# One maximum instruction with two results for pairs of score blocks in neighbouring PSUM banks

## The chip, the cores and the metric

The kernel runs on the 8 cores of one Trainium2 chip. A pair of cores shares one of four batch entries, and each core of a pair owns every second token as its queries; the cores do not talk to each other. The metric is the device time of the slowest core in microseconds. Inside a core, TensorE (PE, with its weight loads as PEld) multiplies, VectorE (DVE) and ScalarE (ACT) read what PE left in PSUM, GpSimd (POOL) works on SBUF, and SyncE (SP) issues the DMAs. PSUM has 8 banks; one bank holds 128 x 512 float32 here.

## What is computed

A transformer block on x of 4 x 2048 x 256: attention with a relative position bias and 16 heads of 16 channels, and a feed-forward layer with binarized weights, both on the normalised x, both added to x. What matters here is the softmax:

```python
energy = jnp.einsum('bhqd,bhkd->bhqk', q, k)
energy = energy + bias[None]
att = jax.nn.softmax(energy / (scaling * temp), axis=-1)
out = jnp.einsum('bhqk,bhkd->bhqd', att, v)
```

The softmax needs, for each query, the largest of its 2048 scores before the exponentials are taken.

## The kernel before, in words

A core has 1024 queries and 2048 keys for each of 16 heads. The work goes in 32 rounds: round h is head h // 2 with one half (512) of the queries. Each round does the scores twice.

The first time is for the maximum. The round's 512 queries x 2048 keys are cut into 16 blocks of 128 queries x 512 keys. In this document they are block 0 to block 15 of their round; in the code a block is a unit u, and its number is u % 16. `max_unit` (L506) makes one block by one matmul into one of three PSUM banks, 0, 1, 2 (`MAX_BANKS`), in turn. `reduce_unit` on DVE (L925) takes the maximum of each row of the block into one column of `peaks`. Where a block lies near the diagonal (blocks 8 to 11 of the first half of a head's queries, that is of the even rounds) the bias varies, and L922 adds it before the maximum; these are the biased blocks, and the rounds that have them are called biased rounds here, the others plain. Units 2k and 2k + 1 are a pair: the same queries, two chunks of keys, held in the two row halves of the stacks.

The second time is for the exponentials, one and a half rounds later: `scores` (L527) makes the transposed scores, two tiles of 128 keys into two banks of a ring, ACT takes the exponentials of both at once (L724), and `times_v` (L550) multiplies four tiles by v, one matmul call for each tile; a call shows as two entries in the trace, so such a run of four calls is 8 entries there.

Between the two lies the peak of a round: `take_peak` (L930) reduces the 16 columns to 4, POOL splits it (L1143), PE turns it (`turn_peak`, L567, after block 4 of the next round), DVE copies it (L937) and SP stores it into the query stack, where the exponentials' scores subtract it. The weighted sums of a finished round are added up by `sum_att` (L560, between blocks 0 and 1 of a later round) and divided on DVE (`divide`, L947 and L949).

The blocks, the turned peaks, the sums and the results of the feed-forward layer take the three banks in turn by one running number, the place: bank = place % 3. DVE counts `unit_done` up as it is done with places in order, PE counts `unit_ready` up as it fills them. PE may fill a place when the one three places earlier is done:

```python
def max_slot(place):
    at_least(pe, unit_done, place - 2)
    return MAX_BANKS[place % 3]
```

The order on every engine is written by `schedule()` as one list of steps with made-up times, sorted; each engine walks it and does its own steps. In it a pair's two blocks stand 0.5 apart, the exponentials' scores come after every second block (the odd one), and a `times_v` run comes after every fourth block, between the two blocks of a pair: behind blocks 0, 4, 8 and 12. So PE's order is, from block 12 on: block 12, `times_v`, block 13, scores, block 14, block 15, scores, block 0 of the next round, `times_v`, the sums, block 1, scores.

Of the kernel before, what the change touches and what calls it, by code (L numbers as in the profile page):

```python
# [10 lines left out]
ALU = mybir.AluOpType  # L11
ACT = mybir.ActivationFunctionType
AX = mybir.AxisListType
# [18 lines left out]
QCHUNKS = OWN // CHUNK  # L32
# [28 lines left out]
ROUNDS = HEADS * QCHUNKS  # L61
UNITS = CHUNKS * TPC
# [4 lines left out]
MAX_BANKS = (0, 1, 2)  # L67
# [89 lines left out]
MAX_DONE = {a[1]: a[0] + 1 for k, a in STEPS if k == "max"}  # L157
# [7 lines left out]
def unit_of(u):  # L165

    return u // UNITS, u % UNITS // (2 * TPC), u % (2 * TPC) // 2, u % 2


def at_least(engine, sem, value):  # L170
# [5 lines left out]
def build(nc, x, wq, bq, wk, bk, wv, bv, wp, bp, tab, temperature, w1t, b1, w2t, b2, out):  # L176
    with ExitStack() as ctx:
        def sb(name, shape, dt=F32):
            return ctx.enter_context(nc.sbuf_tensor(name, shape, dt))

        def sem(name):
            return ctx.enter_context(nc.semaphore(name))
# [37 lines left out]
        peaks = sb("peaks", [P, 2, TPC, CHUNKS])  # L220
# [54 lines left out]
        ps = ctx.enter_context(nc.psum_tensor("ps", [P, 8, CHUNK], F32))  # L275
# [22 lines left out]
        unit_ready, unit_done = sem("unit_ready"), sem("unit_done")  # L298
# [23 lines left out]
        def head_round(h):  # L322
            return h // QCHUNKS, h % QCHUNKS
# [115 lines left out]
        def _(pe):  # L439
# [53 lines left out]
            def max_unit(place, u):  # L493

                h, pair, s, half = unit_of(u)
                n, c = head_round(h)
                if n == 0:

                    needs = {(0, 0): 0, (0, 1): 1, (1, 0): 2}.get((c, pair))
                    if needs is not None and s == half == 0:  # L500
                        pe.wait_ge(first_loaded[needs], 16 * FIRST_LOADS[needs])
                elif u % (QCHUNKS * UNITS) == 0:
                    pe.wait_ge(stack_loaded[n % SLOTS], 16 * STACK_LOADS * ((n - 1) // SLOTS + 1))
                queries = slice((TPC * c + s) * P, (TPC * c + s + 1) * P)
                rows = slice(HALF * half, HALF * half + SROWS)
                pe.matmul(ps[:, max_slot(place), :], q_stack[rows, n % SLOTS, queries],  # L506
                          k_stack[rows, n % SLOTS, pair * CHUNK:(pair + 1) * CHUNK],
                          start=True, stop=True).then_inc(unit_ready, 1)
# [293 lines left out]
        def _(dve):  # L802
# [107 lines left out]
            def reduce_unit(place, u):  # L910
                h, pair, s, half = unit_of(u)
                n, c = head_round(h)
                dve.wait_ge(unit_ready, place + 1)
                src = ps[:, MAX_BANKS[place % 3], :]
                into = peaks[:, h % 2, s, 2 * pair + half:2 * pair + half + 1]
                if c == 0 and s < 2 and pair == 1:

                    dve.wait_ge(bias_loaded[n % 2], 16 * (n // 2 + 1))
                    top = P * s + CHUNK - 1
                    stop = top - CHUNK  # L920
                    near = bias_max[:, n % 2, half, top:(stop if stop >= 0 else None):-1]
                    dve.tensor_tensor_reduce(out=src, in0=src, in1=near, scale=1.0, scalar=-3.0e38,  # L922
                                             op0=ALU.add, op1=ALU.max, accum_out=into).then_inc(unit_done, 1)
                else:
                    dve.tensor_reduce(into, src, AX.X, ALU.max).then_inc(unit_done, 1)  # L925
# [90 lines left out]
            for kind, args in STEPS:  # L1016
                if kind == "max":
                    reduce_unit(*args)
                elif kind == "split_w":
                    split_w(*args)  # L1020
                elif kind == "peak":
                    take_peak(*args)
                elif kind == "turn":
                    take_turned(*args)
                elif kind == "sum":
                    divide(*args)
                elif kind == "scales":
                    hidden_scales()
                elif kind == "y":
                    take_y(*args)  # L1030
                elif kind == "o_turn":
                    take_o(*args)
                elif kind == "project" and args[-1] == KT - 1:
                    take_projected(*args[:-1])
# [205 lines left out]
```

## Time and profile before

| | us |
|---|---|
| median of 3 runs | 474.81 |
| lowest and highest of them | 473.87, 475.31 |
| profiled execution: span of its slowest core (core 4) | 472.9 |
| spans of all cores in it | 468.9 to 472.9 |
| busy in that span: PE, DVE, ACT, POOL | 434.2, 380.7, 352.6, 202.0 |

The span is from the first to the last instruction of the slowest core, so the start and the end of the execution lie outside it; the median stands 1.9 us above it. A busy time is the union of an engine's instructions. Instructions of PE overlap one another, and so do those of DVE by a little: a DVE instruction's record begins before the one ahead of it has ended. So two starts tell more than a duration where instructions follow each other closely.

### The profile page before, as it was taken

To read this page: it belongs to the slowest core of one execution; us is meant where nothing else is said; L and a number is where in the kernel's file an instruction comes from. 1 tells how busy PE (TensorE), PEld (TensorE's weight loads), DVE (VectorE), ACT (ScalarE), POOL (GpSimd) and SP (SyncE) were. 2 spreads that over 40 slices of the span, in tenths; PEclk is the share of its full clock that TensorE was granted. 3 is DMA by queue.
4 is the path that set the end of the run, shared out by engine and by line. 5 is a ranking of instruction groups with operands and counts; after the bars stand their busy time and mean duration, and the time that the engine had idled before them with its cause. 6 is when DMAs were issued, how large, how long until landed. Compare 5 with 4: busy or idle time off the path is not lost.

```text
span 472.9 us, 8367 instructions; the slowest of 8 cores (468.9 to 472.9 us)
## 1 busy us (share of the span) xinstructions
PE 434.2 (92%) x2924; PEld 138.6 (29%) x2924; DVE 380.7 (80%) x818; ACT 352.6 (75%) x377; POOL 202.0 (43%) x288
## 2 busy tenths in 40 slices
PE   0387998999999999999999999999999999999996
PEld 0233642222223222253223222222222222223534
DVE  1976868999996987958996978999999999999123
ACT  3466667878788889846788889878878787878480
POOL 8148166222222594846222684852222222223252
PEclk9998998999999999999999999999999999999999
DMA  6913423231314122140313131232231413100002
GB/s 174 271 36 86 73 44 71 78 79 34 90 23 91 24 68 45 35 78 2 91 31 83 23 89 25 36 78 44 70 72 41 90 26 90 23 2 1 2 1 89
DMA packets 26777, 28.51 MB, mean 60 GB/s; under 512 B 5376, under 2 KB 19456, under 8 KB 26736
## 3 DMA queue, kind: packets, MB, share of 16 engines
q1 hardware_dynamic: 26736, 27.99, 26.7%
q8 instruction: 23, 0.38, 0.3%
q14 instruction: 18, 0.15, 0.1%
HBM read 20.36 MB, written 1.20 MB: 46 GB/s over the span
## 4 chain that ended last, share of the span: by engine, by line
PE 53%; DVE 38%; issue 4%; ACT 3%; DMA 2%; SPq 1%; ACTq 0%
DVE peaks L925 32%; PE ps L550 14%; PE ps L506 13%; PE ps L527 6%; PE ps L462 4%; PE ps L534 3%; PE ps L484 3%; PE ps L600 2%; DMA bqk_col<-in_bk 2%; PE ps L620 2%; PE ps L589 2%; PE ps L601 1%; PE ps L590 1%; ACT exps L724 1%; PE ps L560 1%
## 5 line engine op out<-in xcount | busy, mean ns | idle before, releaser
L724 ACT ACTIVATE exps<-ps,exp_scale 128x1024 f32<-128x1024 f32 x256 | 272.4, 1112 | 69.8 <-PE ps L527 47.9
L925 DVE TENSOR_REDUCE peaks<-ps 128x1 f32<-128x512 f32 x448 | 281.9, 680 | 23.1 <-PE ps L506 21.9
L506 PE MATMUL ps<-k_stack,q_stack 48*128 48x512 f16 x512 | 164.9, 386 | 6.6 <-DVE peaks L925 3.2
L527 PE MATMUL ps<-q_stack,k_stack 50*128 50x512 f16 x512 | 147.7, 382 | 2.0 <-ACT q_part L695 0.7
L550 PE MATMUL ps<-exps,v_ones 128*32 128x512 f32 x1024 | 136.4, 605 | 0.0
L1143 POOL TENSOR_SCALAR peak_rest<-peak 128x4 f32<-128x4 f32 x32 | 7.1, 222 | 205.0 <-DVE peak L930 205.0
L506 PEld LDWEIGHTS ps<-k_stack,q_stack 48*128 48x128 f16 x512 | 41.3, 93 | 170.9 <-DVE peaks L925 137.6
L922 DVE CUSTOM_DVE_ANT_0 ps<-ps,bias_max 128x512 f32<-128x512 f32 x64 | 43.5, 702 | 19.5 <-PE ps L506 19.5
L1117 POOL TENSOR_TENSOR early<-early 128x512 f16<-128x512 f32 x32 | 37.1, 1159 | 2.5
L1048 POOL TENSOR_TENSOR early<-early,zero_col 128x512 f16<-128x512 f32 x32 | 33.3, 1039 | 11.4 <-DVE x_in L949 7.7
L527 PEld LDWEIGHTS ps<-q_stack,k_stack 50*128 50x128 f16 x512 | 30.5, 94 | 17.3 <-ACT exps L724 6.3
L550 PEld LDWEIGHTS ps<-exps,v_ones 128*32 128x32 f32 x1024 | 20.1, 108 | 29.8 <-issue 29.8
L731 ACT ACTIVATE early<-ps 128x512 f32<-128x512 f32 x32 | 19.2, 600 | 3.5 <-PE ps L550 3.5
L534 PE MATMUL ps<-bias_exp,flip 128*128 128x128 f16 (+1 forms) x128 | 21.7, 251 | 0.0
L446 PE MATMUL ps<-ident,early 128*128 128x128 f32 x32 | 6.0, 351 | 14.8 <-ACT early L677 14.8
L1153 POOL TENSOR_TENSOR hid_parts<-early,hid_parts 128x512 f16<-128x512 f32 x16 | 18.5, 1155 | 1.3
L1098 POOL TENSOR_TENSOR k_part<-qk_val,k_part 128x512 f16<-128x512 f32 x8 | 9.7, 1217 | 19.2 <-DVE k_part L841 17.4
L1048 POOL TENSOR_TENSOR hid_parts<-early,zero_col 128x512 f16<-128x512 f32 x16 | 16.6, 1039 | 1.3
L1151 POOL TENSOR_TENSOR early<-early,hid_inverse 128x512 f32<-128x512 f32 x16 | 16.6, 1039 | 0.0
L560 PEld LDWEIGHTS ps<-fold,early 128*128 128x128 f16 x256 | 8.5, 96 | 26.1 <-DVE peaks L925 24.3
L600 PE MATMUL ps<-sign,hid_parts 128*128 128x256 bf16 x64 | 14.5, 273 | 0.7 <-issue 0.6
L601 PE MATMUL ps<-sign,hid_parts 128*128 128x256 bf16 x64 | 14.4, 273 | 0.0
(136 smaller groups left out, 389.1 us busy)
## 6 DMA issues: line engine op xcount, KB each, us to landing
bias_max<-bias_dram SPq DMA_DIRECT2D x16, 640.0 KB, 4.7
bias_exp<-bias_dram SPq DMA_DIRECT2D x16, 256.0 KB, 4.2
x_in<-in_x SPq DMA_DIRECT2D x4, 512.0 KB, 9.7
q_stack<-q_part SPq DMA_DIRECT2D x30, 64.0 KB, 2.3
k_stack<-k_part SPq DMA_DIRECT2D x30, 64.0 KB, 2.3
k_stack<-k_part SPq DMA_DIRECT2D x34, 32.0 KB, 2.0
q_stack<-q_part SPq DMA_DIRECT2D x34, 32.0 KB, 2.0
hid_parts<-in_w1t SPq DMA_DIRECT2D x1, 1024.0 KB, 7.0
```

The costliest lines, as they stand in the source:

```text
L506: pe.matmul(ps[:, max_slot(place), :], q_stack[rows, n % SLOTS, queries], k_stack[rows, n % SLOTS, pair * CHUNK:(pair + 1) * CHUNK], start ...
L527: last = pe.matmul(ps[:, bank + b, :], k_stack[rows, n % SLOTS, i * P:(i + 1) * P], q_stack[rows, n % SLOTS, c * CHUNK:(c + 1) * CHUNK], s ...
L534: last = pe.matmul(ps[:, bank + b, 0:width], flip16[:, :], bias_exp[:, n % 2, 2 * half + part, 2 * P - width:2 * P], start=False, stop=par ...
L550: last = pe.matmul(ps[g * VCOLS:(g + 1) * VCOLS, ATT_BANK, :], v_ones[:, key_tile, n, :], exps[:, tile % RING, :], start=quad == 0, stop=q ...
L600: pe.matmul(dst, hid_high[:, m, cols], sign2[:, m, :], start=m == 0, stop=False)
L601: last = pe.matmul(dst, hid_low[:, m, cols], sign2[:, m, :], start=False, stop=m == HT - 1)
L724: act.activation(exps[:, at:at + len(tiles), :], ps[:, bank:bank + len(tiles), :], ACT.Exp, scale=exp_scale[:, 0:1]).then_inc(ring_taken, 1)
L731: act.activation(att, ps[:, ATT_BANK, :], ACT.Copy).then_inc(att_copied, 1)
L922: dve.tensor_tensor_reduce(out=src, in0=src, in1=near, scale=1.0, scalar=-3.0e38, op0=ALU.add, op1=ALU.max, accum_out=into).then_inc(unit_ ...
L925: dve.tensor_reduce(into, src, AX.X, ALU.max).then_inc(unit_done, 1)
L1048: return pool.tensor_tensor(to, what, zero_col[:, 0:1].to_broadcast([P, what.shape[1]]), ALU.add)
L1117: pool.tensor_tensor(att_parts[:, 1, :], att, att_parts[:, 0, :], ALU.subtract).then_inc(att_split, 1)
```

## The change

A pair of neighbouring units whose places follow each other and whose first bank is 0 or 1 (so that the second bank lies right behind) gets one `tensor_reduce` over 128 x 2 x 512 with two results, where neither is biased and the pair before it was not merged. It waits until both blocks are ready and counts both done at its end. PE's, ACT's, POOL's and SP's instructions and their order stay as they are.

```diff
+def merged_pairs():
+
+    pairs = set()
+    for u in range(0, UNITS * ROUNDS, 2):
+        h, pair, s, _ = unit_of(u)
+        biased = h % QCHUNKS == 0 and s < 2 and pair == 1
+        in_line = MAX_DONE[u + 1] == MAX_DONE[u] + 1 and MAX_DONE[u] % 3
+        if in_line and not biased and u - 2 not in pairs:
+            pairs.add(u)
+    return pairs
+
+
+MERGED = merged_pairs()
...
             def reduce_unit(place, u):
                 h, pair, s, half = unit_of(u)
                 n, c = head_round(h)
+                if u - u % 2 in MERGED:
+                    if half == 0:
+                        dve.wait_ge(unit_ready, place + 2)
+                        bank = MAX_BANKS[place % 3]
+                        dve.tensor_reduce(peaks[:, h % 2, s, 2 * pair:2 * pair + 2], ps[:, bank:bank + 2, :], AX.X,
+                                          ALU.max).then_inc(unit_done, 2)
+                    return
                 dve.wait_ge(unit_ready, place + 1)
```

The rule picks 76 of 256 pairs. Worked out from the list of steps, 25 of them are blocks 12 and 13, which have a `times_v` run between them on PE (rounds 2, 4, 6, 8, 10 and 12 to 31); 2 have a late projection between them (round 1: blocks 8 and 9, and 14 and 15); 49 have nothing between them, mostly blocks 6 and 7, and blocks 2 and 3 or 10 and 11 of the rounds up to 12.

DVE's order in a plain round of the second half, from the copy of the turned peak (behind block 4) to the division in the next round, before:

```order
L937 CAST peak_rows<-ps 8x128 [waits peak_loaded0,unit_ready]
L925 TENSOR_REDUCE peaks<-ps 128x1 [waits unit_ready] x11
L930 TENSOR_REDUCE peak<-peaks 128x4 [waits peak_split,unit_done]
L925 TENSOR_REDUCE peaks<-ps 128x1 [waits unit_ready]
L947 RECIPROCAL rden<-ps 128x4 [waits unit_done,unit_ready]
```

and with the change, where L947 is the single maximum and L932 the one with two results:

```order
L959 CAST peak_rows<-ps 8x128 [waits peak_loaded0,unit_ready]
L947 TENSOR_REDUCE peaks<-ps 128x1 [waits unit_ready]
L932 TENSOR_REDUCE peaks<-ps 128x2 [waits unit_ready]
L947 TENSOR_REDUCE peaks<-ps 128x1 [waits unit_ready] x4
L932 TENSOR_REDUCE peaks<-ps 128x2 [waits unit_ready]
L947 TENSOR_REDUCE peaks<-ps 128x1 [waits unit_ready] x2
L952 TENSOR_REDUCE peak<-peaks 128x4 [waits peak_split,unit_done]
```

Of the eleven single maxima (blocks 5 to 15) four became two: blocks 6 and 7, and blocks 12 and 13.

PE's order from block 12 to block 1 of the next round, which is the same in both kernels (L506 a score block, L550 `times_v`, L527 the exponentials' scores, L560 the sums):

```order
L506 MATMUL ps<-k_stack,q_stack 128x512 [waits unit_done]
L550 MATMUL ps<-exps,v_ones 32x512 [waits ring_taken]
L550 MATMUL ps<-exps,v_ones 32x512 x3
L506 MATMUL ps<-k_stack,q_stack 128x512 [waits unit_done]
L527 MATMUL ps<-q_stack,k_stack 128x512 [waits peak_loaded1,ring_taken]
L527 MATMUL ps<-q_stack,k_stack 128x512
L506 MATMUL ps<-k_stack,q_stack 128x512 [waits unit_done] x2
L527 MATMUL ps<-q_stack,k_stack 128x512 [waits ring_taken]
L527 MATMUL ps<-q_stack,k_stack 128x512
L506 MATMUL ps<-k_stack,q_stack 128x512 [waits unit_done]
L560 MATMUL ps<-fold,early 128x32 [waits att_split,unit_done]
```

The first row is block 12 and the fourth block 13. Block 15, the second of the x2, fills the bank of block 12; the next L506, block 0 of the next round, fills that of block 13. Nothing moved here: what moved is when `unit_done` lets these two go. Between that block 0 and the sums stands one more `times_v` run, which reads as the one above and is left out.

## Rows read from the trace of the kernel before

**Rows 1.** The page: busy time by engine, and the chain that ended last.

```profile
PE 434.2 (92%) x2924; PEld 138.6 (29%) x2924; DVE 380.7 (80%) x818; ACT 352.6 (75%) x377; POOL 202.0 (43%) x288
...
PE 53%; DVE 38%; issue 4%; ACT 3%; DMA 2%; SPq 1%; ACTq 0%
```

**Rows 2.** Who waited for whom: us in total, times, longest us.

```profile
PEld ps L506 <- DVE peaks L925: 137.6, 269, 0.8
```

**Rows 3.** DVE's groups by line and shape: busy us, mean ns; idle before.

```profile
L925 DVE TENSOR_REDUCE peaks<-ps 128x1 f32<-128x512 f32 x448 | 281.9, 680 | 23.1 <-PE ps L506 21.9
...
L852 DVE TENSOR_REDUCE ends<-early 128x1 f32<-128x1024 f32 x1 | 1.2, 1220 | 3.5 <-DMA bqk_col<-in_bk 3.5
...
L853 DVE TENSOR_REDUCE ends<-early 128x1 f32<-128x512 f32 x1 | 0.7, 676 | 0.0
```

**Rows 4.** DVE in order of time (start, us), round 21: blocks 5, 6, 12, 13.

```profile
316.56 0.67 DVE L925 TENSOR_REDUCE peaks<-ps 128x1 f32<-128x512 f32 x1
...
317.16 1.27 DVE L925 TENSOR_REDUCE peaks<-ps 128x1 f32<-128x512 f32 x2
...
320.83 1.38 DVE L925 TENSOR_REDUCE peaks<-ps 128x1 f32<-128x512 f32 x2
...
321.51 1.29 DVE L925 TENSOR_REDUCE peaks<-ps 128x1 f32<-128x512 f32 x2
```

**Rows 5.** PE in order of time, round 21: blocks 6, 7, 8, 9, and from 12's times_v.

```profile
316.50 0.57 PE L506 MATMUL ps<-k_stack,q_stack 48*128 48x512 f16 x2
...
317.29 0.39 PE L506 MATMUL ps<-k_stack,q_stack 48*128 48x512 f16 x1
...
318.60 0.39 PE L506 MATMUL ps<-k_stack,q_stack 48*128 48x512 f16 x1
...
320.09 1.06 PE L550 MATMUL ps<-exps,v_ones 128*32 128x512 f32 x8
321.09 0.39 PE L506 MATMUL ps<-k_stack,q_stack 48*128 48x512 f16 x1
...
321.32 0.64 PE L506 MATMUL ps<-k_stack,q_stack 48*128 48x512 f16 x2
...
322.35 0.37 PE L506 MATMUL ps<-k_stack,q_stack 48*128 48x512 f16 x1 [0.18 <-DVE peaks L925]
...
323.65 0.36 PE L560 MATMUL ps<-fold,early 128*128 128x32 f16 x8
```

**Rows 6.** DVE at the end of round 21: block 15, then the division.

```profile
322.72 0.68 DVE L925 TENSOR_REDUCE peaks<-ps 128x1 f32<-128x512 f32 x1
...
324.12 0.17 DVE L947 RECIPROCAL rden<-ps 128x4 f32<-128x4 f32 x1
```

**Rows 7.** Sums on PE and a division that waits for them, round 13.

```profile
213.92 0.36 PE L560 MATMUL ps<-fold,early 128*128 128x32 f16 x8
...
214.32 0.18 DVE L947 RECIPROCAL rden<-ps 128x4 f32<-128x4 f32 x1 [0.59 <-PE ps L560]
```

**Rows 8.** A biased round (20): block 13 on PE and on DVE.

```profile
310.54 0.39 PE L506 MATMUL ps<-k_stack,q_stack 48*128 48x512 f16 x1
...
310.96 0.69 DVE L925 TENSOR_REDUCE peaks<-ps 128x1 f32<-128x512 f32 x1 [0.62 <-PE ps L506]
```

**Rows 9.** Round 12: block 13 on DVE, and the next score block it takes.

```profile
208.25 0.69 DVE L925 TENSOR_REDUCE peaks<-ps 128x1 f32<-128x512 f32 x1 [0.62 <-PE ps L506]
...
210.64 1.29 DVE L925 TENSOR_REDUCE peaks<-ps 128x1 f32<-128x512 f32 x2
```

**Rows 10.** Stretches of 2 us: start:end, length, busy PE, PEld, DVE, ACT, POOL, PEclk.

```profile
62.00:64.00 2.00, 2.00 (x11) 0.66 (x10) 1.18 (x3) 1.26 (x2) 1.86 (x4) 1.00 0.04 10
...
72.00:74.00 2.00, 0.77 (x6) 0.10 (x2) 1.73 (x5) 2.00 (x4) 0.86 (x1) 0.91 0.96 203
74.00:76.00 2.00, 1.88 (x5) 0.73 (x6) 1.74 (x8) 1.07 (x2) 1.54 (x5) 0.50 0.28 51
...
440.00:442.00 2.00, 2.00 (x19) 1.25 (x17) 0.42 (x1) 0.20 (x1) 0.00 (x0) 1.00 0.01 2
```

## The prediction

> **What bounds the kernel now.** I read the page first. PE is busy for 92% of the span and DVE for 80%, and the chain that ended last runs over PE for 53% and over DVE for 38% [rows 1]: neither alone sets the time, the two hand work to each other. The waits say the same one-sidedly: PE's weight loads for score blocks wait 137.6 us in total for a maximum, while DVE's single maxima wait 21.9 us for one [rows 2, 3]. From that alone DVE looks like the bound, and saving DVE instructions like a gain. The starts in order of time say more. Where blocks follow each other freely, DVE starts one every 0.60 us (block 5 at 316.56, block 6 at 317.16) although one lasts 0.68 [rows 3, 4]. But block 13 starts 0.68 after block 12 (320.83, 321.51) [rows 4]. The missing 0.08 is a wait for PE: block 13's matmul starts at 321.09, behind the times_v run that began at 320.09 [rows 5], and DVE starts 0.42 later. The biased round shows the same 0.42 (310.54 to 310.96) with 0.62 of plain idle time ahead of it [rows 8]. So on DVE the second block of a pair that times_v splits is already the block that comes late: DVE takes the first block while PE multiplies by v, then is kept waiting. The loop that sets the pace is: a block done on DVE, its bank free, the next block on PE, times_v, the next block, DVE.
>
> **What one merged instruction costs.** Two reductions of SBUF rows show that 512 more elements take 1220 - 676 = 544 ns [rows 3]. On 680 ns that gives 1.22 us for a merged one, and 0.60 + 0.54 = 1.14 us from its start to the next free start, against 1.20 for two: 0.06 saved. If the second result or the bank border cost as much as a new instruction, it would be 1.36 and nothing saved. I take 1.22, because a row of the same operation of twice the length gives it, and keep 1.36 for the range. A block's bank is handed on shortly after its end: block 5 ends at 316.56 + 0.67 = 317.23, and the matmul that fills its bank, block 8, starts at 317.29 [rows 4, 5], 0.06 later.
>
> **The 25 pairs split by times_v (blocks 12 and 13).** Count time from block 13's matmul. The merged instruction needs both blocks, so it starts when block 13's maximum started before, at 0.42. The first block, until now reduced under times_v, is reduced after it.
> 1. It ends at 0.42 + 1.22 = 1.64, and with the 0.06 both banks are free at 1.70. Before, block 12's bank had been free long ago.
> 2. Block 15 needs block 12's bank. Its matmul was the second of the two from 321.32, each 0.39 long and 0.64 together [rows 3, 5], so it started at 321.57, which is 0.48 here. Now it starts at 1.70: PE stands still for up to 1.22 us, and behind it in PE's queue are the exponentials' scores, block 0 of the next round, times_v and the sums.
> 3. Block 0 needs block 13's bank, also free at 1.70; it follows block 15 as block 14 follows block 13, 0.23 later (321.09, 321.32) [rows 5]: 1.93. Before it started at 1.26, held by that bank, so part of the stall is time in which PE would have waited anyway.
> 4. From block 0 to the sums (times_v between) it is 1.30 (322.35, 323.65) [rows 5]: 3.23. The division starts 0.40 after the sums where it waits for them [rows 7]: 3.63. Before it started at 324.12, which is 3.03 [rows 5, 6]. So it is **0.60 late**.
> 5. The path over DVE alone gives less: block 14 at 0.42 + 1.14 = 1.56, block 15 at 2.16, and from block 15 to the division 1.40 as before (322.72, 324.12) [rows 6]: 3.56, or 0.53 late. PE's path ends last.
> After the division come blocks 1 to 4, the turned peak and block 5 at the same distances on both engines. I find no slack there that gives the 0.60 back, so each round keeps it.
>
> Round 12 pays nothing: a result of the feed-forward layer stands behind its block 13 on PE, block 14 is not taken before 210.64 and the merged one ends at 208.25 + 1.22 = 209.47 [rows 9]. Round 31 pays the whole 1.22 of step 2: no block 0 follows that would have waited, and PE is full from there on (2.00 of 2.00 us) [rows 10]. That is 23 x 0.60 + 1.22 = **15.0 us**.
>
> **The other 51 pairs.** In 49 nothing stands between the blocks. Blocks 6 and 7 are both there in time: their matmuls end at 317.07, DVE comes to them at 317.16 [rows 4, 5]. The merged one ends at 318.38, both banks are free at 318.44, and the matmul that takes block 6's bank, block 9, starts at 318.60 anyway, behind times_v [rows 5]. The 0.06 saved goes into the wait for block 9: worth nothing; at most 49 x 0.06 = 2.9 us. In round 1 a late projection splits two pairs; PE is full there (2.00 of 2.00) [rows 10] and the stall is at most the 1.22 of step 2 for the first, and about half of that for the second, as ACT is full where it ends (72 to 74 us) [rows 10]: between 0 and 1.8. I take **1.0**, the first pair's stall mostly kept.
>
> **The sum.** 472.9 + 15.0 + 1.0 = 488.9 us of span. The median of the runs stands 1.9 over the profiled span of 472.9, so the forecast is **490.8 us**.
>
> **The rivals.**
> - *DVE is the bound after all, faster.* If block 13 were ready by the time DVE comes to block 12, merging would only remove starts: 76 x 0.06 = 4.6 us, so 470.2. It decides at block 13's matmul: it would have to start 0.42 before 320.83, at 320.41; it starts at 321.09 [rows 4, 5]. For it speaks the 137.6 us of PE waits [rows 2]. Chance 0.04. The Trainium skill's "VectorE: DVE Perf Modes", section "Rules for kernel authors", backs this rival: it says to minimise the number of operations, since the flush after each comes regardless. By its table of costs (120 cycles of fixed cost for a PSUM source at 0.96 GHz, 125 ns) an estimate would be 76 x 0.125 = 9.5 us saved; the 0.06 from the rows is half of that, as starts overlap the end of the instruction ahead.
> - *No change.* PE's late work could be taken up by waits further on, as between the gelu stages, where engines wait for each other. Against it: block 13 is what DVE starts on after 0.42 in the plain and in the biased round alike [rows 4, 5, 8], so no round is seen in which it lies waiting. 474.8, chance 0.04.
> - *PE alone is the bound.* Then the whole stall of step 2 counts in every round: 24 x 1.22 + 1.0 = 30.3, so 505.1. For it: PE's 92%. Against it: block 0 waits for DVE before the change too [rows 5]. Chance 0.05.
> - *The clock falls.* PE stood still for 1.23 of the 2 us from 72 on, and the granted clock went to 0.50 in the next two, the 1.2 GHz level [rows 10]. The new stalls are up to 1.2 us, once a round. If each made the following times_v run (1.00 us from 320.09 to 321.09 [rows 5]) run at half speed, that adds 24 x 1.0: 514.8. Chance 0.03. The skill's "TensorE: Matmul & The Clock Gate", section "A second HAM failure mode: psum-queue depth-cycling", states such a case: short idle times between groups of matmuls while PSUM banks are cycled made the clock go down and up again.
> - *The merged instruction is far dearer* than 1.36 us, as two results from two banks of PSUM stand in no row: over 496. Chance 0.03.
>
> **How the numbers follow.** The forecast has 0.81. Its range: below, DVE's path alone (24 x 0.53 = 12.7), no loss in round 1 and all 2.9 saved in the 49 pairs: 474.8 + 9.8 = 484.6. Above, an instruction of 1.36, so 0.14 more for each: 23 x 0.74 + 1.36 + 1.8 = 20.2, so 495.0. The rivals outside hold 0.19, so the range stays **484.6 to 495.0**. 0.3% (1.4 us) is about what a measurement of this kernel can tell from no change. Faster by more than that: 0.04; within: 0.04; slower: 0.92.
>
> **What would show it.** Right: the merged maxima at 1.22 us; in each late round some 0.6 us more between the peaks, which stand 10.55 apart in a plain round now (block 13 at 310.96 and 321.51 [rows 4, 8]); DVE idle for 0.6 us or more ahead of the merged blocks 12 and 13, waiting for PE; block 15's matmul about 1.7 us behind block 13's; blocks 6 and 7 without effect on block 9. Wrong: if block 15's matmul comes as early as now, if the plain rounds stay at 10.55, or if the granted clock drops behind the stalls.

## The result, and the profile after

The change made the kernel slower: 493.38 us (median of 4 runs, 492.8 to 494.89) against 475.06 (median of 4, 473.87 to 476.08), a ratio of 1.039 with a 95% interval of 1.0365 to 1.0415. That is 18.3 us more, where 16.0 were forecast; 493.38 lies inside the range of 484.6 to 495.0.

The page after, of its slowest core (core 1), in the lines that answer to [rows 1]; the third is the granted clock in 40 equal slices:

```profile
span 492.8 us, 8367 instructions; the slowest of 8 cores (490.1 to 492.8 us)
...
PE 424.3 (86%) x2924; PEld 136.1 (28%) x2924; DVE 377.4 (77%) x742; ACT 355.4 (72%) x377; POOL 202.2 (41%) x288
...
PEclk9997999999999999999999999999999999999999
...
PE 52%; DVE 38%; issue 4%; ACT 3%; DMA 2%; SPq 1%; DVEq 0%; ACTq 0%
```

DVE has 76 instructions fewer (742 against 818) and is busy for 377.4 us where it was 380.7, so the change does what it says. The shares of the chain are nearly what they were (PE 52% for 53%, DVE 38% in both), so they do not show what became longer. The groups of maxima, answering to [rows 3], and the waits, to [rows 2]:

```profile
L947 DVE TENSOR_REDUCE peaks<-ps 128x1 f32<-128x512 f32 x296 | 191.5, 681 | 8.5 <-PE ps L521 7.7
L932 DVE TENSOR_REDUCE peaks<-ps 128x2 f32<-128x1024 f32 x76 | 93.0, 1224 | 34.9 <-PE ps L521 34.9
```

```profile
PEld ps L521 <- DVE peaks L947: 76.5, 164, 0.8
PEld ps L521 <- DVE peaks L932: 68.6, 57, 2.0
...
DVE peaks L932 <- PE ps L521: 34.9, 30, 1.9
...
PE ps L521 <- ACT exps L739: 26.8, 23, 1.2
```

A merged maximum lasts 1.224 us, the 1.22 of the prediction. In front of the 76 of them DVE now waits 34.9 us for a block, where it waited 21.9 us in front of all 448 single ones. And PE has a wait that it had not: 26.8 us in 23 waits of up to 1.2 us ahead of a score block. This one is put down to ACT, and that is a trap: the exponentials' scores behind the block do wait for ACT, but the block itself waits for `unit_done` alone, which DVE counts up. PE in round 21, answering to [rows 5]:

```profile
331.45 0.39 PE L521 MATMUL ps<-k_stack,q_stack 48*128 48x512 f16 x1
331.76 1.06 PE L565 MATMUL ps<-exps,v_ones 128*32 128x512 f32 x8
332.76 0.39 PE L521 MATMUL ps<-k_stack,q_stack 48*128 48x512 f16 x1
...
332.99 0.38 PE L521 MATMUL ps<-k_stack,q_stack 48*128 48x512 f16 x1
334.54 0.39 PE L521 MATMUL ps<-k_stack,q_stack 48*128 48x512 f16 x1 [1.17 <-ACT exps L739]
...
334.77 0.38 PE L521 MATMUL ps<-k_stack,q_stack 48*128 48x512 f16 x1
335.07 1.06 PE L565 MATMUL ps<-exps,v_ones 128*32 128x512 f32 x8
336.07 0.36 PE L575 MATMUL ps<-fold,early 128*128 128x32 f16 x8
```

and DVE in the same stretch, answering to [rows 4] and [rows 6]:

```profile
330.70 1.89 DVE L947 TENSOR_REDUCE peaks<-ps 128x1 f32<-128x512 f32 x3
333.25 1.23 DVE L932 TENSOR_REDUCE peaks<-ps 128x2 f32<-128x1024 f32 x1 [0.67 <-PE ps L521]
334.40 1.28 DVE L947 TENSOR_REDUCE peaks<-ps 128x1 f32<-128x512 f32 x2
335.71 0.17 DVE L952 TENSOR_REDUCE peak<-peaks 128x4 f32<-128x16 f32 x1
335.80 0.68 DVE L947 TENSOR_REDUCE peaks<-ps 128x1 f32<-128x512 f32 x1
336.48 0.18 DVE L969 RECIPROCAL rden<-ps 128x4 f32<-128x4 f32 x1
```

Block 12's matmul is at 331.45, times_v from 331.76, block 13 at 332.76. DVE has been idle for 0.67 us and starts the merged maximum at 333.25; it ends at 334.48, and block 15, whose bank was block 12's, starts at 334.54, 0.06 later. So DVE let PE go there, not ACT, although an exponential of ACT ends at 334.52, closer still. Counted from block 13's matmul, block 15 starts at 1.78 (0.48 before), block 0 at 2.01 (1.26 before), the division at 3.72 (3.03 before): **0.69 us late**. In the other rounds whose blocks 12 and 13 are merged, the merged maximum starts at 0.49 and block 15 at 1.77 to 1.78 too, but for round 17. A plain round is longer by as much: from block 13 of round 20 to that of round 21 it is 11.25 us, where it was 10.55. Round 12 pays nothing, as put: from its block 13 to the next round's it is 15.46 us in both kernels.

In round 17 the merged maximum starts 0.86 us behind block 13's matmul, where it is 0.49 in the others, and PE stands still for 1.54 us; the trace names DVE there. All eight cores show it. On core 2 (block 13's matmul at 278.03), PE, then DVE, then three stretches with the columns of [rows 10] and two for DMA behind them:

```profile
280.17 0.39 PE L521 MATMUL ps<-k_stack,q_stack 48*128 48x512 f16 x1 [1.54 <-DVE peaks L932]
```

```profile
278.89 1.23 DVE L932 TENSOR_REDUCE peaks<-ps 128x2 f32<-128x1024 f32 x1 [1.04 <-PE ps L521]
```

```profile
279.00:281.00 2.00, 0.83 (x8) 0.33 (x12) 2.00 (x3) 0.97 (x2) 0.94 (x2) 1.00 0.30 58
281.00:283.00 2.00, 2.00 (x20) 0.42 (x12) 1.42 (x5) 1.53 (x2) 1.24 (x4) 0.54 0.45 85
283.00:285.00 2.00, 2.00 (x16) 0.59 (x13) 1.97 (x5) 1.41 (x2) 1.84 (x3) 0.61 0.32 66
```

Behind this stall the granted clock falls on cores 2, 4, 6 and 7: on core 2 from 1.00 to 0.54 and 0.61 of full speed in the next two stretches, that is to the 1.2 GHz level in most of them. On these cores the way from block 13 of round 17 to that of round 18 takes 17.75 us, where the other four cores take 16.90. The slowest core is one of those that keep the full clock.

### The profile page after: what moved, and what is told of

Read it like the earlier page. It is cut to its first block, busy times and chain, and to the rows that moved or that the text cites. A ratio compares the mean times of both kernels' runs of the same rounds, so it can differ in the third digit from the quotient of the medians.

```text
span 492.8 us, 8367 instructions; the slowest of 8 cores (490.1 to 492.8 us)
## 1 busy us (share of the span) xinstructions
PE 424.3 (86%) x2924; PEld 136.1 (28%) x2924; DVE 377.4 (77%) x742; ACT 355.4 (72%) x377; POOL 202.2 (41%) x288
## 4 chain that ended last, share of the span: by engine, by line
PE 52%; DVE 38%; issue 4%; ACT 3%; DMA 2%; SPq 1%; DVEq 0%; ACTq 0%
DVE peaks L947 20%; PE ps L565 15%; PE ps L521 14%; DVE peaks L932 10%; PE ps L542 6%; PE ps L549 3%; PE ps L477 3%; PE ps L499 3%; DMA bqk_col<-in_bk 2%; PE ps L615 2%; PE ps L635 2%; PE ps L604 1%; PE ps L616 1%; PE ps L605 1%; DVE x_in L971 1%
## 5 line engine op out<-in xcount | busy, mean ns | idle before, releaser
L947 DVE TENSOR_REDUCE peaks<-ps 128x1 f32<-128x512 f32 x296 | 191.5, 681 | 8.5 <-PE ps L521 7.7
L521 PE MATMUL ps<-k_stack,q_stack 48*128 48x512 f16 x512 | 161.6, 385 | 35.0 <-ACT exps L739 26.8
L542 PE MATMUL ps<-q_stack,k_stack 50*128 50x512 f16 x512 | 150.7, 382 | 1.3 <-ACT exps L739 0.6
L932 DVE TENSOR_REDUCE peaks<-ps 128x2 f32<-128x1024 f32 x76 | 93.0, 1224 | 34.9 <-PE ps L521 34.9
L521 PEld LDWEIGHTS ps<-k_stack,q_stack 48*128 48x128 f16 x512 | 40.2, 93 | 188.0 <-DVE peaks L947 76.5
L615 PE MATMUL ps<-sign,hid_parts 128*128 128x256 bf16 x64 | 14.5, 273 | 0.7 <-issue 0.6
```

The lines of the kernel that those rows point to most:

```text
L542: last = pe.matmul(ps[:, bank + b, :], k_stack[rows, n % SLOTS, i * P:(i + 1) * P], q_stack[rows, n % SLOTS, c * CHUNK:(c + 1) * CHUNK], s ...
L615: pe.matmul(dst, hid_high[:, m, cols], sign2[:, m, :], start=m == 0, stop=False)
L932: dve.tensor_reduce(peaks[:, h % 2, s, 2 * pair:2 * pair + 2], ps[:, bank:bank + 2, :], AX.X, ALU.max).then_inc(unit_done, 2)
```

## The experiments

Each run changes the changed kernel or the kernel before in one place. `split_by(u)` is what the list of steps has right behind unit u: its partner, a times_v run ("pv") or a late projection ("late").

**Only the 49 pairs with nothing between.**

```diff
-MERGED = merged_pairs()
+MERGED = {u for u in merged_pairs() if split_by(u) == u + 1}
```

> Only the 49 pairs with nothing between their blocks on PE are merged. Theory (the loss comes from pairs that times_v or a late projection splits): no loss, 474 to 475 us; in the changed kernel the rounds 5 to 11 that have only such pairs came 0.03 us early each, so at most about 0.5 us is gained. Rival (a merged maximum costs by itself, as both banks come free late): 49 of 76 of the 18 us, about 487 us. Rival (VectorE's starts are the bound): 49 x 0.06 = 2.9 us faster, 472 us.

Measured: 474.9 us against 475.05, ratio 0.9997 (0.9981 to 1.0012). Of the 76 pairs, 49 cost nothing and bring nothing that can be told. Both rivals of this run, 487 and 472 us, fall.

**Only the 25 pairs that times_v splits.**

```diff
-MERGED = merged_pairs()
+MERGED = {u for u in merged_pairs() if split_by(u) == "pv"}
```

> Only the 25 pairs that a times_v run splits (blocks 12 and 13) are merged. Theory: the whole of the late-round loss, 23 x 0.69 (as the changed kernel's trace shows per round) + 1.3 in the last round = 17 us, about 492 us. Rival (the merged instruction itself costs): 25 of 76 of the 18 us, about 481 us.

Measured: 491.85, ratio 1.0348 (1.0319 to 1.0377), 16.8 us more: a third of the merged pairs makes nine tenths of the loss.

**The wait alone.** In these 25 rounds two single maxima, the first of which waits for both blocks.

```diff
-                    if half == 0:
-                        dve.wait_ge(unit_ready, place + 2)
-                        bank = MAX_BANKS[place % 3]
...
+                    dve.wait_ge(unit_ready, place + 2 - half)
+                    col = 2 * pair + half
+                    dve.tensor_reduce(peaks[:, h % 2, s, col:col + 1], ps[:, MAX_BANKS[place % 3], :], AX.X,
+                                      ALU.max).then_inc(unit_done, 1)
```

> In those 25 rounds the two single maxima stay, but the first one waits until both blocks are there. Theory (the wait for block 13 is the loss, the late release of block 12's bank adds a little): the first starts 0.42 behind block 13's matmul, block 12's bank is free at 0.42 + 0.68 + 0.06 = 1.16 and block 13's at 1.76, blocks 14 and 15 are reduced from 1.62 and 2.22 and the division starts at 2.22 + 1.40 = 3.62 instead of 3.03: about 0.6 us for each, 475 + 24 x 0.6 = 489 us. Rival (it is the one instruction that frees two banks together): little is left, 475 to 478 us.

Measured: 489.21, ratio 1.0294 (1.027 to 1.0317), 14.2 us more. Round 21 of it on DVE (block 13's matmul at 328.56):

```profile
328.99 1.29 DVE L937 TENSOR_REDUCE peaks<-ps 128x1 f32<-128x512 f32 x2 [0.60 <-PE ps L527]
330.19 1.28 DVE L952 TENSOR_REDUCE peaks<-ps 128x1 f32<-128x512 f32 x2
331.51 0.17 DVE L957 TENSOR_REDUCE peak<-peaks 128x4 f32<-128x16 f32 x1
331.59 0.68 DVE L952 TENSOR_REDUCE peaks<-ps 128x1 f32<-128x512 f32 x1
```

Block 15 starts at 1.17 there and the division at 3.63, 0.60 late. So 14.2 of the 16.8 us need no merged instruction: the first block waiting for the second is enough. Block 14 (330.19) starts 1.63 behind block 13's matmul. With the merged one in its place it is the same:

```profile
330.02 0.39 PE L527 MATMUL ps<-k_stack,q_stack 48*128 48x512 f16 x1
...
330.52 1.22 DVE L938 TENSOR_REDUCE peaks<-ps 128x2 f32<-128x1024 f32 x1 [0.67 <-PE ps L527]
331.66 1.28 DVE L953 TENSOR_REDUCE peaks<-ps 128x1 f32<-128x512 f32 x2
```

This is the run with the 25 split pairs: block 13's matmul at 330.02, block 14 on DVE at 331.66, 1.64 later. Where DVE had been idle, merging saved no time at all over two single maxima. The remaining 2.6 us are put down to block 12's bank, which is free at 1.77 instead of 1.17: of the two distances it is the one that differs, and no run of its own changes it alone.

**The stall of PE alone.** DVE as before the change; PE's block 15 waits for block 13's maximum.

```diff
+                if u - 3 in MERGED:
+                    pe.wait_ge(unit_done, MAX_DONE[u - 2])
                 pe.matmul(ps[:, max_slot(place), :], q_stack[rows, n % SLOTS, queries],
```

> VectorE as before the change, nothing merged. In the 25 rounds PE's block 15 waits for block 13's maximum (0.42 + 0.68 + 0.06 = 1.16 behind block 13's matmul) instead of block 12's (0.48): PE stands still 0.68 us longer there. Theory (what counts is VectorE's lateness and block 0's wait, and block 0 waits for the same maximum anyway, 1.26): block 0 moves to 1.39 at most, 0.06 to 0.13 us for each, 476 to 478 us. Rival (a stall of PE counts in full, since PE is the bound): 24 x 0.68 = 16 us, about 491 us.

Measured: 478.06, ratio 1.0065 (1.0045 to 1.0085), 3.0 us more. Round 21 on PE:

```profile
322.30 0.39 PE L529 MATMUL ps<-k_stack,q_stack 48*128 48x512 f16 x1
...
322.52 0.38 PE L529 MATMUL ps<-k_stack,q_stack 48*128 48x512 f16 x1
323.47 0.39 PE L529 MATMUL ps<-k_stack,q_stack 48*128 48x512 f16 x1 [0.56 <-DVE peaks L955]
...
323.70 0.38 PE L529 MATMUL ps<-k_stack,q_stack 48*128 48x512 f16 x1
```

Block 15 starts 1.17 behind block 13, 0.69 later than before; block 0 starts at 1.40, 0.14 later. A stall of 0.69 us on an engine that is busy for 92% of the span cost about 0.1 us a round, since block 0 would have waited for the same maximum anyway. The rival that PE alone is the bound falls.

**times_v out of the pair.** Two runs: first nothing merged, then blocks 12 and 13 merged in the same 25 rounds.

```diff
-            steps.append((made + 2 * (quad + 1) + PV_LAG, "pv", h, quad))
+            steps.append((made + 2 * (quad + 1) + PV_LAG + 0.5, "pv", h, quad))
...
-        steps += [(made + 0.1, "att", h), (made + (SUM_LAG if h < ROUNDS - QCHUNKS else END_SUM_LAG), "sum", h)]
+        steps += [(made + 0.6, "att", h), (made + (SUM_LAG if h < ROUNDS - QCHUNKS else END_SUM_LAG), "sum", h)]
```

> Nothing merged, but the times_v runs stand behind the odd block and the scores, so that none splits a pair. The base for the next run. Its own time is open: the loop changes to a block, times_v, a block of the next pair; worked out by the same distances four blocks take 2.60 us instead of 2.47, up to 0.5 us a round, so 475 to 491 us.

> As the run before, with blocks 12 and 13 merged in the same 25 rounds as in the change. Theory (what costs is times_v between the two blocks): within 2.5 us of the run before (at most 0.1 us for each pair). Rival (merging blocks 12 and 13 costs wherever times_v stands, by two banks coming free together): 24 x 0.7 = 17 us above the run before.

Measured: 509.55 (ratio to the kernel before 1.0736, 1.0721 to 1.0751) and 509.44 (1.0734, 1.072 to 1.0749). The base is much slower than I had worked out, 509.6 instead of at most 491; why was not followed up, and this order is no way to go. But on it the merged pair costs nothing. PE and then DVE of the second run, round 21:

```profile
340.76 0.39 PE L527 MATMUL ps<-k_stack,q_stack 48*128 48x512 f16 x1 [0.35 <-DVE peaks L953]
...
341.29 1.06 PE L571 MATMUL ps<-exps,v_ones 128*32 128x512 f32 x8
342.29 0.63 PE L527 MATMUL ps<-k_stack,q_stack 48*128 48x512 f16 x2
```

```profile
341.25 1.23 DVE L938 TENSOR_REDUCE peaks<-ps 128x2 f32<-128x1024 f32 x1
342.71 1.29 DVE L953 TENSOR_REDUCE peaks<-ps 128x1 f32<-128x512 f32 x2 [0.24 <-PE ps L527]
```

The merged maximum (341.25 to 342.48) now runs beside times_v (341.29 to about 342.29), and DVE is idle behind it until block 14 is there. The same two banks come free together as in the change, and here it costs nothing. But this order has waits that the kernel before has not: without merging, block 15 starts 1.54 and block 0 1.98 behind block 13's matmul in it, and with the merged pair 1.77 and 2.00. So the late banks are hidden by the slower base, and the run does not show that they would be harmless in the order of the kernel before; that the merged instruction is not dear in itself, it does show.

**Blocks 14 and 15 in the place of 12 and 13.**

```diff
-        if in_line and not biased and u - 2 not in pairs:
+        if in_line and not biased and u - 2 not in pairs and split_by(u) == u + 1:
...
-MERGED = merged_pairs()
+MERGED = {u for u in merged_pairs() if split_by(u) == u + 1}
```

> Only pairs with nothing between them, with blocks 14 and 15 taken in the place of 12 and 13 where the banks allow it: 72 merged pairs, 21 of them blocks 14 and 15. Theory: block 15 is there before VectorE comes to block 14 (0.48 + 0.42 = 0.90 against 1.03 behind block 13's matmul), so nothing waits; behind them VectorE sets the pace up to the division (block 0 in hand since 1.68), so the 0.04 that a merged maximum saves there counts in part: 0 to 1 us faster, 474 to 475 us. Rival (any merged pair late in the round costs 0.7 us): 21 x 0.7 = 15 us slower.

Measured: 474.56 against 474.41, ratio 0.9994 (0.998 to 1.0008): not to be told from the kernel before. Round 21 of it, block 13's matmul at 322.05:

```profile
323.08 1.22 DVE L938 TENSOR_REDUCE peaks<-ps 128x2 f32<-128x1024 f32 x1
...
325.01 0.18 DVE L975 RECIPROCAL rden<-ps 128x4 f32<-128x4 f32 x1
```

The division starts 2.96 behind block 13's matmul, where it was 3.03: here, where DVE sets the pace and both blocks are there, a merged maximum does bring some 0.07 us. It comes every time: from block 13 of round 13 to that of round 31 all eight cores take 209.3 to 209.4 us in this run, where they took 210.4, that is 0.06 for each of the 18 rounds. For all 21 pairs that would be some 1.2 us, and the time of the slowest core does not show it: its interval ends at 0.9 us faster. Of the cores in these executions 30 of 88 had a mean granted clock of 0.993 or less, against 43 of 176 in the kernel before; whether that hides the gain was not tested.

**The two pairs of round 1.**

```diff
-MERGED = merged_pairs()
+MERGED = {u for u in merged_pairs() if split_by(u) == "late"}
```

> Only the two pairs of round 1 that a late projection splits are merged. Theory: the first block waits for the projection (1.3 us of PE) as it waits for times_v in the other pairs: in the changed kernel round 1 took 1.35 us longer on all cores, so 476 to 476.5 us. Rival (taken up later, where PE waits for its operands before round 2): 475 us.

Measured: 475.69 against 474.41, ratio 1.0023 (1.001 to 1.0035), 1.3 us by the medians and 1.1 by the ratio, a little under the 476 to 476.5 expected. In the trace all eight cores pay 1.35 us from block 13 of round 0 to that of round 1 (16.22 against 14.87), so the first pair pays it. From these three parts (16.8, 1.3 and nothing) the 18.3 us are made up to 0.2.

**The same in the traces.** From block 13's matmul of round 13 to that of round 31, 18 rounds, the cores of one kernel agree to 0.1 us, but for the four whose clock fell:

| kernel | us, all eight cores |
|---|---|
| before | 210.4 |
| the 49 pairs with nothing between | 210.3 to 210.4 |
| blocks 14 and 15 | 209.3 to 209.4 |
| the stall of PE alone | 212.0 to 212.1 |
| the wait alone | 221.1 to 221.2 |
| the 25 split pairs | 223.2 to 223.3 |
| the change | 223.2 to 223.3; 224.1 on cores 2, 4, 6 and 7 |

The wait alone makes 0.60 us a round there, the split pairs 0.71, of which round 17 has 0.02.

**Where 0.07 us come from.** The merged maximum starts 0.49 behind block 13's matmul, a single one 0.42. Two more kernels, each run once and changed in the 25 rounds: two results from one bank, which leaves block 13 out of the peak, and one result from two banks, which leaves an old value in the pair's second column.

```diff
+                    dve.wait_ge(unit_ready, place + 2 - half)
+                    src = ps[:, MAX_BANKS[place % 3], :]
                     if half == 0:
...
+                        dve.tensor_reduce(peaks[:, h % 2, s, 2 * pair:2 * pair + 2],
+                                          src.rearrange("p (a c) -> p a c", a=2), AX.X, ALU.max).then_inc(unit_done, 1)
+                    else:
+                        dve.tensor_reduce(spare[:, :], src, AX.X, ALU.max).then_inc(unit_done, 1)
```

> As e3_wait_only, but block 12's maximum is taken as two halves of 256 with two results from one bank (into the two columns of the pair), and block 13's goes to a spare column, so block 13's maximum is left out of the peak. Asked is only where the 0.07 us comes from by which the merged instruction starts later behind block 13's matmul (0.49 instead of 0.42). If two results cost it: 0.49 here. If the length or the second bank costs it: 0.42.

```diff
-                        dve.tensor_reduce(peaks[:, h % 2, s, 2 * pair:2 * pair + 2], ps[:, bank:bank + 2, :], AX.X,
-                                          ALU.max).then_inc(unit_done, 2)
+                        dve.tensor_reduce(peaks[:, h % 2, s, 2 * pair:2 * pair + 1],
+                                          ps[:, bank:bank + 2, :].rearrange("p b c -> p (b c)"), AX.X, ALU.max).then_inc(unit_done, 2)
```

> As e2_split_only, but the merged maximum gives one result over 1024 elements of both banks, into the pair's first column; the second column keeps what an earlier round left, so the pair's true maximum is only half used. If length or the second bank costs the 0.07 us: 0.49 behind block 13's matmul. If two results cost it: 0.42. The time is that of e2_split_only in both cases, within 2 us (490 to 492 us).

Two results from one bank (488.18 us in one run), PE's block 13 and DVE:

```profile
327.06 0.39 PE L528 MATMUL ps<-k_stack,q_stack 48*128 48x512 f16 x1
...
327.49 0.69 DVE L939 TENSOR_REDUCE peaks<-ps 128x2 f32<-128x512 f32 x1 [0.60 <-PE ps L528]
```

One result from two banks (492.23 us in one run):

```profile
329.97 0.39 PE L527 MATMUL ps<-k_stack,q_stack 48*128 48x512 f16 x1
...
330.46 1.22 DVE L938 TENSOR_REDUCE peaks<-ps 128x1 f32<-128x1024 f32 x1 [0.67 <-PE ps L527]
```

0.43 and 0.49, and so on all cores in each of the 25 rounds of both runs, but for round 17 of the second: the second result costs nothing, the 1024 elements in two banks cost the 0.07. Whether the length or the second bank does it was not told apart. In round 17 the long instruction starts at 0.84 here and at 0.86 in the run with the 25 split pairs, and the short ones at 0.42; what holds the long one there is not shown.

## Why the prediction held, and what in it was off

- *The loop and the place.* Right: the late second block is the loss. The wait alone makes 14.2 of the 16.8 us, the 49 pairs without `times_v` between make none, and with `times_v` moved out of the pair the same merged instruction costs nothing, on a slower base.
- *The merged instruction.* Its length, 1.22, was right (1.224). Its start was wrong: I put it at 0.42, where a single maximum starts, and it is 0.49. With it go steps 1 to 4: banks free at 1.77 instead of 1.70, block 0 at 2.01 instead of 1.93, the sums at 3.31 (336.07) instead of 3.23, the division at 3.72 instead of 3.63. So the term "0.60 for each of 23" was too small: it measured 0.69, 15.9 us instead of 13.8. This is most of the 2.3 us missing in the sum.
- *"0.06 saved".* Wrong where DVE was idle before: the later start takes it back, and nothing was saved. It came only where DVE sets the pace (blocks 14 and 15, 0.06 to 0.07 us).
- *DVE's path (step 5).* Block 14 was put at 1.56 and came at 1.64 (334.40 against 332.76); PE's path did end last.
- *The last round and round 1.* Block 15 of round 31 was forecast 1.22 later and came 1.30 later (1.78 against 0.48), by the same late start. The 1.0 for round 1 was a choice between 0 and 1.8, and came near by luck: its 1.22 as the most for the first pair was too low, as that pair pays 1.35, and the second pays next to nothing.
- *Round 17.* Not foreseen: the merged maximum comes 0.37 later still there, and why stays open.
- *The 49 pairs.* Worth nothing, as put; the bound of 2.9 us was never near.
- *The rivals.* "DVE is the bound": no; the Trainium skill's rule in "VectorE: DVE Perf Modes", section "Rules for kernel authors", to minimise the number of operations did not decide here. By that page's fixed cost the 76 instructions taken away were an estimate of 9.5 us; the run with the 49 pairs shows none of its share. "PE alone": no, 3.0 us for a stall that would have cost 16. "The clock falls": not with each stall, as it was put, but once on four of the eight cores, behind the 1.54 us of round 17, at a cost of 0.85 us. The prediction had named a clock that drops behind the stalls as a sign of being wrong; on these cores the sign showed, for a time that is small against the 18.3 us. The slowest core and three others, with the same stalls, keep the full clock from there to the end of the rounds; so do all eight cores of the profiles with the 25 split pairs and with one result from two banks, which have the stall of round 17 too. What decides was not tested. The going down and up again of the Trainium skill's "TensorE: Matmul & The Clock Gate", section "A second HAM failure mode: psum-queue depth-cycling", does not show from round to round in these runs.

## What to carry to other kernels

An instruction that takes two inputs at once starts when the later one is there and gives both buffers back when the longer work is done. Before merging, read the order on the producer's engine: if other long work stands between the two producers, the consumer loses that cover, and with a short ring of buffers the producer is stalled as well. A busy share, or a long sum of waits for the consumer, does not show this; the starts of the two parts against the producer's do.

## What the runs showed of the hardware that was not expected

A maximum over 128 x 1024 float32 in two PSUM banks starts 0.49 us behind the matmul that it waits for (0.84 to 0.86 in round 17, unexplained), one over 128 x 512 in one bank 0.42 to 0.43, whether it gives one result or two. Merging therefore saved 0.00 us on an idle engine and 0.06 to 0.07 on a busy one, out of two maxima that start 0.60 apart.
